# A three-phase decoder layer: the cross opening with loads ahead, the retention reordered on four score banks, and softmax sums on four tiles of 32 columns

### What does this kernel compute?

```python
x = x + retention(layernorm(x), ...)          # 16 heads of 16
x = x + cross_attention(layernorm(x), ctx, ...)  # ctx is 32 x 1444 x 64, 16 heads
x = x + ffn(layernorm(x), w1, w2, w3)         # 704 hidden, ternary weights

# retention
ret = einsum('bhid,bhjd->bhij', q, k) * D[None]
ret = ret / clip(abs(ret.sum(-1, keepdims=True)), 1.0, None)
attn = einsum('bhij,bhjd->bhid', ret, v)      # then a norm over each head
return gate * g @ Wo + bo
# cross attention
scores = einsum('bhsr,bhlr->bhsl', q_r, k_r)
attn = softmax(scores, axis=-1)
ctx_c = einsum('bhsl,bld->bhsd', attn, kv_r)
return einsum('bhsd,hkd->bhsk', ctx_c, w_kc_kv).transpose(0, 2, 1, 3).reshape(B, S, H * K) @ Wo.T
```

### Which lines change?

Sums over partitions: before, a batch had two units, each with two 64-column tiles, in two banks; after, one unit has four tiles of 32 columns in one bank, each with its own 400 sums, and one copy takes them out. With one unit fewer, the transpose that follows ("turn", 2) stands in the other bank of the ring.

Retention: scores of the upper half go to the two banks of `po`; ScalarE spreads both halves of the queries; `make_gate`, `scale_norm`, `apply_gate`, the row statistics (now of group k+2), the transposes and the projections take other places.

Cross opening: the keys and queries of the first batch are loaded in the last slot of the phase before; `wkc` and `woT` are loaded at the start of the cross phase instead of ahead of it, and the wco products move into chunks 3 to 10 of slot -1. The den unit of slot -1 takes 4 columns, and its inversion is left out.

```diff
 # cross attention: sums over partitions
-                    for rows, part in terms:
-                        for s in range(2):
-                            cols = slice(s * HALF + u[1] * BANK, s * HALF + (u[1] + 1) * BANK)
-                            mm = pe.matmul(ring[DC * s:DC * s + DC, bank, 0:BANK], ones[0:rows], acc[0:rows, part, cols],
-                                           start=rows == LP, stop=(rows, part) == terms[-1])
+                    wide_as, cols = P // 4, BANK if not is_at(n, -1) else 4
+                    for q in range(4):
+                        mm = pe.matmul(ring[wide_as * q:wide_as * (q + 1), bank, 0:cols], ones[0:LP, 0:wide_as],
+                                       acc[0:LP, 1 - parity, q * BANK:q * BANK + cols], start=True, stop=True)
...
-                act.copy(dens[:, j], ring[:, rg.banks[u][0], 0:BANK]).then_inc(read_sem(u), 1)
+                cols = BANK if not is_at(n, -1) else 4
+                act.copy(dens[:, 0:cols], ring[:, rg.banks[u][0], 0:cols]).then_inc(read_sem(u), 1)
...
-                own += [("den", 0), ("den", 1), ("turn", 2)]
+                own += [("den",), ("turn", 2)]
 # retention: ScalarE
-                for h in range(4):
-                    cp = act.activation(qm[:, 0, h], qT[:, 0], ACT.Copy, scale=headmask[:, h:h + 1])
-                cp.then_inc(q_spread0.sem, 1)
+                for c, spread_done in enumerate((q_spread0, q_spread1)):
+                    for h in range(4):
+                        cp = act.activation(qm[:, c, h], qT[:, c], ACT.Copy, scale=headmask[:, h:h + 1])
+                    cp.then_inc(spread_done.sem, 1)
 # retention: VectorE, a slot after (the slot before is in the kernel above)
+                mask_scores(k, 0, {0: lambda: normalise(k + 1, other, (0, 1)),
+                                   1: lambda: normalise(k + 1, other, (2, 3))} if more else {})
+                mask_scores(k, 1, {1: lambda: make_gate(k, parity)})
+                mask_scores(k, 2, {1: lambda: split_low(k + 1) if more else None, 2: lambda: scale_attn(k, 0)})
+                mask_scores(k, 3, {0: lambda: scale_norm(k - 1) if before else None,
+                                   1: lambda: apply_gate(k - 1) if before else None,
+                                   2: lambda: scale_attn(k, 1)})
                 scale_attn(k, 2)
+                if further:
+                    row_sums(k + 2, parity, range(GB))
+                    row_variances(k + 2)
                 scale_attn(k, 3)
 # retention: TensorE
-                    pe.wait_ge(sc_masked.sem, sc_masked.at(k, 4 * b + 2 * c + t - 1))
-                    pe.matmul(sc[0:S, t, 0:GT], kT[part, c, b * S:(b + 1) * S], qm[part, c, :, b * S:(b + 1) * S],
+                    pe.wait_ge(sc_masked.sem, sc_masked.at(k, 4 * b + 2 * c + t - 3))
+                    pe.matmul((sc, po)[c][0:S, t, 0:GT], kT[part, c, b * S:(b + 1) * S], qm[part, c, :, b * S:(b + 1) * S],
...
+                    if b == 1 and more:
+                        turn_xn(k + 1)
                     if b == 2 and more:
-                        turn_xn(k + 1)
-                if more:
-                    project_qk(k + 1, 0)
+                        project_qk(k + 1, 0)
                 turn_attn(k, 2)
                 for q in range(4):
                     attend(k, parity, 3, q)
+                if before:
+                    turn_y(k - 1)
                 if more:
                     project_qk(k + 1, 1)
                 turn_attn(k, 3)
 # cross opening
+            sp.dma_start(wkc[:], d["w_kc_kv"].rearrange("h k e -> k h e")).then_inc(wco_parts.sem, 16)
+            sp.dma_start(woT[:], d["xWoT"].rearrange("(h k) e -> k h e", k=K)).then_inc(wco_parts.sem, 16)
...
+                    if is_at(n, -1) and 3 <= c < 3 + H // 2:
+                        output_weights(c - 3)
```

More of the change, by code:

```diff
@@ L89, in for_groups, with for_groups_further @@
     slot(NG - 1, 1, False)
+def for_groups_further(eng, slot):
+    slot(0, 0, True, True)
+    with eng.Fori(0, (NG - 4) // 2) as i:
+        for parity in (1, 0):
+            slot(i * 2 + (2 - parity), parity, True, True)
+    slot(NG - 3, 1, True, True)
+    slot(NG - 2, 0, True, False)
+    slot(NG - 1, 1, False, False)
 def is_first(k):
@@ L313, in weigh_gate, with slot @@
                                        ALU.mult).then_inc(gate_weighed.sem, 1)
-            def slot(k, parity, more):
-                if more:
-                    rows_rstd(k + 1)
+            def slot(k, parity, more, further):
                 if not is_first(k):
@@ L326, in slot @@
                 weigh_gate(k)
-            for_groups(pool, slot)
+                if further:
+                    rows_rstd(k + 2)
+            rows_rstd(1)
+            for_groups_further(pool, slot)
             group_rstd(NG - 1)
@@ L378, in slot @@
                 act.activation(gate[:], z[:, parity], ACT.Tanh, scale=0.5).then_inc(gate_tanh.sem, 1)
-                for b in range(2):
-                    copy_attn(k, b)
+                copy_attn(k, 0)
                 if more:
                     copy_xnT(k + 1)
-                copy_attn(k, 2)
+                copy_attn(k, 1)
                 if more:
                     copy_qk(k + 1, 0)
-                copy_attn(k, 3)
-                if more:
-                    copy_qk(k + 1, 1)
+                for b in range(2, GB):
+                    copy_attn(k, b)
                 if not is_first(k):
@@ L391, in slot @@
                 if more:
-                    spread_lower(k + 1)
+                    copy_qk(k + 1, 1)
+                    spread(k + 1)
                 act.wait_ge(gn_centred.sem, gn_centred.at(k, 1))
@@ L399, in _ @@
                 copy_qk(0, w)
-            spread_lower(0)
+            spread(0)
             for_groups(act, slot)
@@ L480, in wide @@
                 return t[:].unsqueeze(2).broadcast_to([S, GB * H, HD])
[L482 to L488, removed]
             def sum_heads(k):
@@ L531, in add_output, with slot @@
                                   ALU.add).then_inc(x1_ready.sem, 1)
-            def slot(k, parity, more):
+            def slot(k, parity, more, further):
                 before = not is_first(k)
[L535 to L544, removed]
+                other = 1 - parity
+                mask_scores(k, 0, {0: lambda: normalise(k + 1, other, (0, 1)),
[5 more added lines that the diff above has]
+                                   2: lambda: scale_attn(k, 1)})
@@ L545, in slot @@
                 scale_attn(k, 2)
-                if before:
-                    apply_gate(k - 1)
-                make_gate(k, parity)
+                if further:
+                    row_sums(k + 2, parity, range(GB))
+                    row_variances(k + 2)
                 scale_attn(k, 3)
[L550 to L556, removed]
@@ L557, in slot @@
-                centre(k)
                 for b in range(GB):
+                    if more:
+                        if b == 0:
+                            dve.wait_ge(av_filled.sem, av_filled.at(k - 1, GB))
+                        read_vg(k + 1, other, b)
                     if before:
[L560 to L566, removed]
+                        add_output(k - 1, other, b)
@@ L568, in _ @@
+                    if b == 0:
+                        sum_heads(k)
+                    if b == 1:
+                        centre(k)
+                variance(k)
             row_sums(0, 0, range(GB))
@@ L570, in _ @@
             normalise(0, 0, range(GB))
+            row_sums(1, 1, range(GB))
+            row_variances(1)
             dve.wait_ge(weights_loaded.sem, W_ALL)
@@ L705, in slot @@
                 turn_attn(k, 3)
-                for b in range(GB + 2):
-                    if more and b < GB:
+                for b in range(GB):
+                    if more:
                         project_vg(k + 1, b)
[L709 to L712, removed]
+                    if before:
+                        project_out(k - 1, b)
             turn_xn(0)
@@ L842, in query_weights, with phase_queries @@
         ("cosq", [P, 3, S], F32), ("sinq", [P, 3, S], F32))}
-def phase_queries(nc, d, t, ahead):
+def phase_queries(nc, d, t, ahead, for_cross):
     wch, wcl, ac, cosq, sinq = (t[n] for n in ("wch", "wcl", "ac", "cosq", "sinq"))
@@ L954, in store, with load_first_batch @@
                                      ).then_inc(stored[buf].sem, 16)
+            def load_first_batch():
+                for buf in range(2):
+                    sp.wait_ge(stored[buf].sem, stored[buf].at(0, 128))
+                sp.wait_ge(k_stored[0].sem, k_stored[0].at(0, 32))
+                load_keys(sp, d, for_cross.kr, 0, for_cross.kr_loaded)
+                for j in range(2):
+                    load_half(sp, d, for_cross.qm[:, 0], "qh", 0, j).then_inc(for_cross.qm_loaded.sems[0], 16)
             def slot(k, parity, more):
@@ L958, in slot @@
                     store(k - 1, 3)
+                if is_at(k, NG - 1):
```

(95 more changed lines are left out.)

54 lines of the change are left out of this document (25 added, 29 removed).

### What does the profiler show before the change?

How to read it: one execution, slowest core, us unless ns; L and a number is a source line. 1 busy time by engine, 2 the same in 40 slices (tenths; PEclk the granted TensorE clock), 3 DMA queues, 4 the chain that set the end, 5 groups by cost and what they waited for, 6 DMA issues and landing times. The chain is left out here.

```text
span 2415.7 us, 47477 instructions
## 1 busy us (share of the span) xinstructions
PE 2267.4 (94%) x15390; PEld 1439.1 (60%) x15390; DVE 1705.4 (71%) x2815; ACT 1191.4 (49%) x1922; POOL 1827.2 (76%) x820
## 2 busy tenths in 40 slices
PE   7888857999996899999999999999999999999798
PEld 4555446777773555555555555555555555555588
DVE  5888847888884767767666666766766766667775
ACT  2222212222222566666666666666666666665343
POOL 1455434988894689989989989989989989989311
PEclk8899968999997899999999999999999999999999
DMA  4000015666664342332332332332332332331011
GB/s 140 15 21 20 21 54 147 184 186 172 190 171 122 93 103 65 91 92 62 93 92 62 93 92 62 93 92 62 93 92 62 93 92 62 93 86 38 18 48 41
DMA packets 229570, 211.78 MB, mean 88 GB/s; under 512 B 115288, under 2 KB 204588, under 8 KB 229376
## 3 DMA queue, kind: packets, MB, share of 16 engines
q1 hardware_dynamic: 229504, 210.94, 33.4%
HBM read 127.76 MB, written 59.47 MB: 78 GB/s over the span
## 5 line engine op out<-in xcount | busy, mean ns | idle before, releaser
L1713 POOL TENSOR_TENSOR x_acc<-x_acc,x_prob 121x1600 f32<-121x1600 f32 (+1 forms) x315 | 1138.0, 3613 | 57.5 <-ACT x_prob L1741 35.8
L1741 ACT ACTIVATE x_prob<-x_scores 120x800 f32<-120x800 f32 (+1 forms) x768 | 601.7, 836 | 20.8 <-PE x_scores L2024 11.9
L2044 PE MATMUL x_context<-x_prob,x_kv 120*64 120x400 f32 (+1 forms) x3072 | 600.7, 512 | 0.0
L1846 DVE TENSOR_REDUCE x_mx<-x_ring 115x1 f32<-115x466 f32 (+3 forms) x352 | 221.7, 630 | 254.8 <-PE x_ring L2110 254.8
L1837 DVE TENSOR_REDUCE x_mx<-x_ring 115x2 f32<-115x1024 f32 x310 | 380.2, 1226 | 25.2 <-PE x_ring L2103 9.7
L1761 ACT COPY x_half<-x_ring 115x466 f32<-115x466 f32 (+3 forms) x352 | 190.0, 540 | 347.5 <-PE x_ring L2110 346.9
L2044 PEld LDWEIGHTS x_context<-x_prob,x_kv 120*64 120x64 f32 (+1 forms) x3072 | 186.6, 136 | 259.8 <-issue 259.6
L2024 PE MATMUL x_scores<-x_qh,x_dh 64*120 64x400 f32 (+1 forms) x1536 | 271.3, 349 | 0.0
L2024 PE MATMUL x_scores<-x_ql,x_dh 64*120 64x400 f32 (+1 forms) x1536 | 266.8, 342 | 0.0
L2024 PE MATMUL x_scores<-x_qh,x_dl 64*120 64x400 f32 (+1 forms) x1536 | 266.6, 342 | 0.0
L1850 DVE TENSOR_REDUCE x_mx<-x_half 115x1 f32<-115x466 f32 (+3 forms) x352 | 220.3, 626 | 14.1 <-ACT x_half L1761 12.3
(11 more groups left out here) (194 smaller groups left out, 3633.4 us busy)
## 6 DMA issues: line engine op xcount, KB each, us to landing
x_rden<-scratch_rden SPq DMA_DIRECT2D x66, 200.0 KB, 3.4
scratch_qh<-q_qsh SPq DMA_DIRECT2D x64, 200.0 KB, 3.9
scratch_ql<-q_qsl SPq DMA_DIRECT2D x64, 200.0 KB, 3.7
x_qm<-scratch_qh SPq DMA_DIRECT2D x64, 200.0 KB, 4.1
x_qh<-scratch_qh SPq DMA_DIRECT2D x64, 200.0 KB, 3.4
x_ql<-scratch_ql SPq DMA_DIRECT2D x64, 200.0 KB, 3.7
scratch_kr<-q_krot SPq DMA_DIRECT2D x32, 363.0 KB
x_kr<-scratch_kr SPq DMA_DIRECT2D x32, 363.0 KB
```

Source lines behind the costliest of these rows:

```text
L1713: pool.tensor_tensor(acc[0:rows, parity], first, prob[0:rows, c % PR], ALU.add).then_inc(acc_done.sem, 1)
L1741: act.activation(prob[0:rows, c % PR, u * HALF:(u + 1) * HALF].rearrange("p (j s) -> p j s", j=2), psc[0:rows, u, :, 0:BANK], ACT.Exp).the ...
L1846: dve.tensor_reduce(to, ring[0:block_rows(r), rg.banks[u][0], 0:b - a], AX.X, ALU.max).then_inc(read_sem(u), 1)
L2044: mm = pe.matmul(pav[DC * s:DC * s + DC, j, 0:BANK], kv[0:rows, parity, c], prob[0:rows, c % PR, cols], start=c == 0, stop=c == LC - 1)
```

### How fast was the old version?

| | before |
|---|---|
| median of the timed runs | 2417.3 us |
| the profiled execution's own span | 2415.7 us |
| TensorE busy | 2267.4 us (94%) |
| VectorE busy | 1705.4 us (71%) |
| ScalarE busy | 1191.4 us (49%) |
| GpSimd busy | 1827.2 us (76%) |
| 200 to 300 us (retention): TensorE, VectorE busy | 85.06, 89.04 us |
| 1298 to 1900 us (cross): TensorE, VectorE, ScalarE, GpSimd busy | 601.16, 405.84, 386.98, 550.38 us |

### What happened to the run time?

Change in run time: -1.7%.

| | before | after |
|---|---|---|
| median of the timed runs | 2417.5 us (4 runs, 2417.1 to 2418.7) | 2376.3 us (4 runs, 2369.7 to 2378.9) |
| ratio, 95% interval | | 0.9825 (0.9804 to 0.9845) |
| the profiled execution's own span | 2415.7 us | 2374.2 us |
| TensorE, VectorE busy | 2267.4, 1705.4 us | 2226.0, 1676.3 us |
| 200 to 300 us: granted clock | 1.00 | 0.91 |

The traces differ by 41.5 us. Four marks divide it: the last cast of the queries' phase starts at 745.1 us before and 736.5 us after; the sums of the first batch are matmuls at 809.57 and 793.61 us, those of the last batch but one (31 batches on) at 2218.72 and 2179.43 us.

The account below looks back on a forecast made before the run. TensorE was taken to set the pace of the cross phase (busy 601 of 602 us), and VectorE to be busy 89 of 100 us in retention. Sum: 2417.3 - 28 - 7 - 4 = 2378 us, range 2362 to 2396 us.

Parts of the forecast that it names:

- 28 us from the sums: Cross phase, sums over partitions: 0.9 us less TensorE time a batch, counted 31 times, 28 us in all.
- 7 us from the opening: Cross opening: keys' transposes start at 755.6 instead of 762.95 us because the keys are there at once; 7 us saved.
- 4 us from retention: Retention: VectorE loses work but gets new idle time before the last scaling; 0.5 us a group, 4 us in all.
- the 15 us either way: Retention: the range of 2362 to 2396 us was said to allow this phase 15 us either way.
- GpSimd moved along: Cross phase: GpSimd, busy 550 of 602 us, is released by the same chunks and should move along; no size given.
- The estimate of the matmul time: Cross-phase sums: retention pushes as many columns through 32-column tiles in 0.89 us, so four tiles run side by side.
- 0.67 us from the tiles: Cross-phase sums: eight matmul records taking 1.56 us on 64-column tiles should save 0.67 us in the new form.
- some 0.25 us from the transpose that no longer waits: Transpose behind the sums: in the other bank it needn't wait for the copy; about 0.25 us of TensorE's own time.
- 2 us were set for waiting for the later load of the weights: Cross opening: the moved products of the weights must wait for their load, which may give back some 2 us.
- The shorter sums were to give 2 us as well: Cross opening: the short sums give as much as the wait for the weights' load may cost, some 2 us.
- the 1.43 us of the spread: Retention: VectorE, busy 89 of 100 us, loses the spread, 1.43 us.
- The rival, that four tiles wouldn't overlap at 400 columns: Cross-phase sums: tiles take twice 1.56 us, retention gains nothing, about 2459 us; chance of a slower kernel 0.04.

### Why was the prediction right, and where a step was off?

The forecast was 2378 us (2362 to 2396), as 28 us from the sums, 7 us from the opening and 4 us from retention. Measured were 2376.3 us, 41.2 us less than before. The main part was foreseen by its mechanism; that the sum came within 2 us owes something to luck, since two of its terms, the sums and retention, met their size by other ways than told. The range reaches 16 us down and 18 us up from the forecast, a little more than the 15 us either way by which it was explained.

**The main cause is the sums over partitions in the cross phase.** With that part of the change alone in the kernel before (the sums on four tiles in one bank, one copy, and the transpose behind it in the other bank), the time fell from 2418.5 to 2390.1 us, 28.4 us. TensorE is the pace there (601 of 602 us busy). The sums took 1.56 us on two 64-column tiles and take 0.88 us on four of 32 columns, and the transpose behind them starts 0.81 instead of 1.64 us after their start. GpSimd moved along, as forecast: it is busy some 1290 us in the 31 batches before and after. The estimate of the matmul time, taken from retention's value products, which push 3,200 columns through 32-column tiles in 0.89 us, held to 0.01 us. The Trainium skill's page "TensorEngine Tiling (Array Packing)", section "Theoretical Speedup", gives up to 4x for a small dimension of 32 and up to 2x for 64; by that rule, the trace agrees: 1.56 to 0.88 us is a factor of 1.8.

**How that gain comes about was told wrong in part.** The forecast priced two terms side by side, 0.67 us from the tiles and some 0.25 us from the transpose that no longer waits. They don't stand side by side. With tiles of 32 columns and the banks left as they were the sums also took 0.88 us, and the kernel 2418.7 us, no faster at all: the transpose waited for a copy behind two exponentials that end no sooner. The tiles' gain depends on the transpose being in the other bank. What the bank alone would bring wasn't run. By an estimate it is 0.15 us a batch, where 0.25 us was forecast: a transpose that doesn't wait starts 0.07 us ahead of the shown end of the sums (0.81 of 0.88 us), which with sums of 1.56 us is 1.49 us behind their start instead of 1.64 us. The size was off as well: 0.9 us a batch was forecast, 0.70 us came with this part alone (45.46 to 44.75 us, 21.8 us in 31 batches) and 0.75 us in the whole change (23.3 us). That the part still brought 28.4 us is partly luck: its trace has 2.7 us ahead of the first batch's sums and 2.5 us behind the last batch but one that the forecast hadn't in that term.

**The opening came as forecast.** 7 us were forecast from loading the first keys and queries a phase earlier and moving the weights' products; alone this brought 8.0 us, and the trace of the whole change shows 7.4 us. The first transpose came 7.1 us sooner behind the last cast of the queries, as forecast. 2 us were set for waiting for the later load of the weights; TensorE waited for it 0.28 us once with the opening alone, and not at all in the whole change. The shorter sums were to give 2 us as well. As the first batch's sums came no more than 7.1 us sooner, the products among the chunks took back what those sums gave.

**Retention came to the forecast size by luck.** Forecast were 0.5 us a group, 4 us in all, since VectorE loses work but its new order would make TensorE wait; with retention's part alone the time fell by 5.5 us. But the mean period of a group went from 36.66 to 36.55 us in the whole change, 0.8 us in seven periods. The rest lies outside the periods that the forecast reasoned about: 2.8 us ahead of the first centring and 5.0 us behind the last.

The wait is there, 3.98 us in the group shown. Two things were missed, and they nearly cancel. VectorE lost far more than the 1.43 us of the spread (the multiplication of the queries by the head masks, which ScalarE took over): centring fell from 2.56 to 1.22 us and scaling by the deviations from 3.40 to 1.22 us in the groups shown, because they no longer run beside GpSimd's long operations (from 60 to 320 us VectorE is busy 225.7 us before and 199.2 us after). On the other side TensorE's clock fell to 0.50 for 6.2 us behind its wait.

What the wait costs was seen by taking retention's part alone and altering it. With normalising and gating moved behind the masks, and TensorE's transposes of the gated rows behind a projection, the same retention took 2379.0 instead of 2413.0 us: 34.0 us lay in that order, and the period fell to 31.7 us. With the wait kept but filled by 22 matmuls without use it took 2403.4 us: so the clock is a cost of its own, some 10 us of the 34 us. The fill had removed its fall in four of six groups only, which were 1.6 to 3.1 us shorter; with 3 us in each of the two others it would be some 15 us, an estimate. The runs of retention's part alone reach from 2403.7 to 2415.8 us, so these sizes are known to some us. How much of the 34.0 us is due to each of the two moves wasn't tried apart.

The rival, that four tiles wouldn't overlap at 400 columns, is ruled out by the 0.88 us that the eight records took.

### What carries over to other kernels?

A shorter instruction on the busiest engine is worth nothing if what follows it waits for a reader of its buffer; here 0.67 us a batch of shorter sums brought nothing without the other bank. Look up when that reader becomes free, and move the follower to another buffer together with the change. When an engine loses much work and the period stays, look for the new wait on the other engine and for TensorE's granted clock behind it: the wait is then paid twice. An instruction that takes twice its usual time should be read beside GpSimd's timeline before it is priced.

### What did the runs show that wasn't expected?

Some of VectorE's operations take two to three times as long beside GpSimd's, and end at a fixed distance behind the end of GpSimd's. In the kernel before (the timeline at one group's scaling and centring):

```profile
164.32 2.39 POOL L324 TENSOR_TENSOR a_x<-a_x,a_bo 100x1024 f32<-100x1024 f32 x1
164.39 3.40 DVE L509 TENSOR_TENSOR a_gn<-a_cent,a_grstd 100x1024 f32<-100x1024 f32 x1 [1.16 <-POOL a_grstd L305]
...
174.97 2.37 POOL L312 TENSOR_TENSOR a_gateb<-a_gate,a_gnb 100x1024 f32<-100x1024 f32 x1
175.85 2.56 DVE L497 SCALAR_TENSOR_TENSOR a_cent<-a_s,a_att 100x1024 f32<-100x1024 f32 x1
```

GpSimd's end at 166.71 us plus 1.08 us is VectorE's end at 167.79 us, and 177.34 plus 1.07 us is 178.41 us, where the same operations take 1.22 us alone: they seem to have stood until GpSimd was done. All twelve such pairs of the kernel before between 60 and 300 us end 1.08 or 1.09 us apart. VectorE's sums over one tensor, just ahead of the centring, take 1.21 us beside GpSimd's operation and 1.20 us without it. A small operation was held as well, in the kernel whose normalising and gating stood behind the masks: 2.00 us for 4 columns, ending at 153.30 us, GpSimd's multiplication at 153.27 us (it takes 0.17 us elsewhere):

```profile
150.86 2.41 POOL L324 TENSOR_TENSOR a_gateb<-a_gate,a_gnb 100x1024 f32<-100x1024 f32 x1
...
151.30 2.00 DVE L432 TENSOR_SCALAR a_veps<-a_mv 100x4 f32<-100x4 f32 x1
```

The Trainium skill's page "SBUF — State Buffer", section "Who interferes with whom", says that a VectorE instruction with two SBUF inputs, or one in a two-port mode, and a GpSimd instruction that reads SBUF exclude each other, and the later one waits; by that rule, the trace agrees.

The other was that matmuls whose result nobody reads can pay: 22 of them, put into a wait of 4 us, made the kernel 9.7 us faster, as the clock stayed up behind four of six waits. That it fell twice all the same, behind a TensorE that had stood 1.15 us at most, isn't explained by any run here.
